# One layer on eight cores: head loads on two queues, router and adapter in one product, three banks under the first projections, low-rank columns inside the dense product

## The chip, the cores and the metric

The kernel runs on the 8 cores of one Trainium2 chip. Each core computes one sequence of a batch of eight; no core talks to another. The metric is the device time of the slowest core in microseconds (us), the median of three runs of the kernel before.

## The reference, cut to what matters

Each core has a sequence of 128 tokens with 512 features, all in fp32.

```python
# 1. conditioned projection: dense + top-2 of 8 low-rank experts
base   = x @ W.T                                   # 512 x 512
logits = x @ Wr.T + 5 * one_hot(language)          # 8 experts
topw, topi = top_k(logits, 2); weights = softmax(topw)
gates  = sum(one_hot(topi) * weights)
h      = x @ A.T                                   # 8 experts x 16 ranks = 128 columns
h1     = base + 2 * (h * gates) @ B
# 2. Mamba-2 block on h1: in-projection to 8192 gates, 8192 + 2048 conv channels, 128 dt
#    4-tap causal conv + silu, segment scan with decays, D skip, gate, group RMS norm,
#    out-projection 8192 -> 512;   x = x + block(h1)
# 3. second conditioned projection: dense + one of 5 low-rank adapters of rank 32
x2 = x @ W2.T + 0.5 * (x @ lora_A[label]) @ lora_B.T
# 4. FFN on x2: RMS norm, int8-like rounding of rows, gate/up (1376), silu, product,
#    rounding, down projection, all with weights rounded per row;  out = x + ffn
```

## The kernel before

Names in brackets are lines of kernel.py. TensorE is PE, VectorE DVE, ScalarE ACT, GpSimd POOL, and SP is the engine that issues nearly all transfers.

**Head.** SP issues the loads in this order: xT (256 KB), cwt in two halves (L320, 512 KB each, the dense weights of step 1), cat (L321, the adapter weights A), cbt (B), wdt (dt weights), then wq[0], wq[1] ... (L289, 1024 KB each: the in-projection weights of four 128-wide tiles). ACT issues crt (router, 16 KB), lang_id, label_id and two rows hrow (dt_bias and A_log). PE first runs 20 products on a tile of ones (L957, WARM_START), then the router's logits (L964, 8 columns, and L966 for the language bias), then 18 more products on ones (L957, WARM_LOAD), then the turn of hrow (L970) and the label's one-hot (L972), the dense product into four PSUM banks (L978), the adapter product (L984), the turned gates (L989), B (L994), dt (L1085). DVE meanwhile finds the two best experts and their gates in 13 short operations (L670 to L695). The result is hT, on which every later projection waits.

**Conv stretch.** Projections L1000 make one quad (four 128x128 tiles of 32 instructions in all) each. The first six quads of conv channels are numbered c = 0 to 5 (c 0 to 3 are B and C, 4 and 5 the first of x). project_conv(c) writes bank psH[c % 2]; ACT makes the first tap (L508) and DVE the other three (L722, 12 instructions), both from that bank; ACT applies silu; PE multiplies B by C (L1019, "gram"). A quad may start only when the taps of the quad two before are done, since it takes the same bank: `need(pe, taps_done, TD * (c - 1))`. Gates go to bank psG (project_gate).

**Rounds.** Then 16 rounds q = 0 to 15. Round q turns four tiles (L1039), projects conv quad q + 6, spreads decays (L1027), makes the scan product (L1048), projects gates q + 1 and adds the out-projection of round q - 1 (L1076). DVE scans, multiplies, gates; it also finds the row maxima of the FFN weights (L787), which POOL rounds and SP turns by transfers. wq has 6 buffers, wo (out-projection weights) 4.

**Tail.** After the last round PE turns the result (L1151), makes the 32 columns of the selected adapter as a product of its own (L1159, 4 k-steps), the dense product in two halves of 256 columns (L1166), each followed by its low-rank part (L1170). ACT squares each half (L623) for the RMS norm, DVE makes the mean square (L867), weights each half by rms_w (L872), and takes its maximum (L874); POOL takes the power -0.5. Then the rounding of x3 (ACT the low half, L628; DVE the high), gate and up products (L1194), and the down product in two halves of 256 (L1214). The weight scales of the FFN go through DRAM (L362) and come back spread over all partitions as gu_s (L365) and wd_s (L366); DVE waits for both before L901.

## Time and profile before

| | us |
|---|---|
| three runs | 274.07, 275.19, 276.20; median 275.19 |
| the profiled execution, device time | 276.29 |
| its slowest core, core 4, first to last instruction | 274.6 |
| its fastest core, core 5 | 269.7 |
| around the span (276.29 - 274.6) | 1.7 |
| PE busy on core 4 | 266.3 of 274.6 (97%) |
| DVE, ACT, POOL busy | 210.6, 132.2, 82.4 |
| moved by DMA | 74.37 MB, mean 271 GB/s |

The span runs from the first to the last instruction of a core. A busy PE is not a PE at its peak: it is also counted busy while it runs products on ones, and at either clock. Times inside the profile count from the start of the span of the core that the view names.

### The profile page before, as it was taken

The numbers are of one execution on the slowest core, as the hardware profiler recorded it, in microseconds if no ns is written. First come the engines' busy times: TensorE is split into PE (matmuls) and PEld (weight loads), VectorE is DVE, ScalarE is ACT, GpSimd is POOL, SyncE is SP. The second block draws the span as 40 slices with busy tenths as digits, with TensorE's granted clock in tenths as the row PEclk, the third lists the DMA queues.
The fourth block names the chain that finished last, engine by engine and source line by source line (L and its number), as shares of the span: only waits on it lengthen the run. The fifth ranks groups of instructions, "written<-read, shape, count | busy, mean of one in ns | idle before, by whom it ended". The sixth has DMA issues, their size and how long they took to land.

```text
span 274.6 us, 5093 instructions; the slowest of 8 cores (269.7 to 274.6 us)
## 1 busy us (share of the span) xinstructions
PE 266.3 (97%) x1895; PEld 210.1 (77%) x1897; DVE 210.6 (77%) x535; ACT 132.2 (48%) x274; POOL 82.4 (30%) x126
## 2 busy tenths in 40 slices
PE   8999899999999999999999999999999999999895
PEld 6799798988787878777787878787878777546444
DVE  2313789999799959887986989699969998633494
ACT  1017444876546357355735372636365556522220
POOL 1005241035343250508352223413360512200150
PEclk9999999999999999999999999999999999999999
DMA  6999999999999999999999999999999990405101
GB/s 101 357 302 345 320 347 322 347 333 322 297 308 291 310 309 315 260 364 303 318 338 269 301 316 371 316 368 312 361 320 329 369 236 8 153 0 199 54 1 38
DMA packets 30376, 74.37 MB, mean 271 GB/s; under 512 B 19715, under 2 KB 20143, under 8 KB 23439
## 3 DMA queue, kind: packets, MB, share of 16 engines
q1 hardware_dynamic: 30055, 73.82, 89.0%
q8 instruction: 15, 0.25, 0.4%
q0 software_dynamic: 144, 0.20, 0.3%
q14 instruction: 10, 0.08, 0.1%
q10 hardware_dynamic: 152, 0.02, 0.0%
HBM read 69.33 MB, written 0.37 MB: 254 GB/s over the span
## 4 chain that ended last, share of the span: by engine, by line
PE 89%; DVE 7%; ACT 2%; issue 1%; POOL 0%; DVEq 0%; ACTq 0%
PE psH L1000 22%; PE psG L1000 22%; PE psO L1076 18%; PE psY L1048 6%; DVE cv L722 3%; PE psS L1027 3%; PE psO L957 3%; PE psT L1039 3%; PE psH L1076 3%; PE psH L978 1%; ACT cv L508 1%; PE psH L1214 1%; PE psY L1166 1%; PE psS L1166 1%; DVE us L908 1%
## 5 line engine op out<-in xcount | busy, mean ns | idle before, releaser
L1000 PE MATMUL psH<-hT,wq 128*128 128x128 f32 x640 | 74.9, 275 | 1.8 <-DVE cv L722 1.8
L1000 PEld LDWEIGHTS psH<-hT,wq 128*128 128x128 f32 x640 | 73.0, 192 | 2.4 <-DVE cv L722 2.4
L722 DVE SCALAR_TENSOR_TENSOR cv<-psH,cw,cv 128x127 f32<-128x127 f32 (+2 forms) x240 | 63.1, 338 | 4.2 <-ACT cv L508 4.2
L1000 PE MATMUL psG<-hT,wq 128*128 128x128 f32 x512 | 61.4, 278 | 0.0
L1000 PEld LDWEIGHTS psG<-hT,wq 128*128 128x128 f32 x512 | 58.4, 192 | 3.2 <-issue 3.2
L508 ACT ACTIVATE cv<-psH,cb,cw 128x128 f32<-128x128 f32 x80 | 30.1, 457 | 55.1 <-PE psH L1000 55.1
L1076 PE MATMUL psO<-wo,xn 128*128 128x512 f32 x112 | 51.1, 598 | 0.0
L392 POOL TENSOR_TENSOR sq<-sq 128x256 f32<-128x256 f32 x15 | 11.8, 786 | 101.2 <-ACT sq L544 101.2
L737 DVE TENSOR_TENSOR_SCAN LM<-psS,keep_gt 128x512 f32<-128x512 f32 x32 | 37.2, 1203 | 0.0
L1076 PEld LDWEIGHTS psO<-wo,xn 128*128 128x128 f32 x112 | 20.1, 190 | 19.8 <-issue 15.2
L538 ACT ACTIVATE xn<-xg,ncol 128x128 f32<-128x128 f32 x64 | 20.4, 389 | 26.8 <-DVE xg L761 26.8
L446 POOL TENSOR_SCALAR raw<-raw,finv 128x512 f32<-128x512 f32 (+1 forms) x26 | 21.8, 850 | 15.9 <-DVE finv L791 15.9
L749 DVE TENSOR_TENSOR X<-psT,dts 128x512 f32<-128x512 f32 x16 | 11.0, 689 | 19.3 <-PE psT L1039 19.3
L531 ACT ACTIVATE LM<-LM 128x512 f32<-128x512 f32 x32 | 19.1, 625 | 13.2 <-DVE LM L737 13.1
L745 DVE TENSOR_TENSOR LM<-LM,G 128x512 f32<-128x512 f32 x32 | 23.5, 778 | 1.0 <-ACT LM L531 1.0
L787 DVE TENSOR_REDUCE fmax<-raw 128x2 f32<-128x1024 f32 (+1 forms) x15 | 19.8, 1317 | 0.0
L455 POOL TENSOR_SCALAR q_raw<-raw 128x1024 bf16<-128x1024 f32 (+1 forms) x15 | 17.4, 1157 | 6.2 <-DMA guT<-q_raw 5.3
L1048 PEld LDWEIGHTS psY<-LM,X 128*64 128x64 f32 x256 | 13.6, 136 | 6.8 <-issue 5.9
L755 DVE SCALAR_TENSOR_TENSOR y<-hs,dcol,psY 128x128 f32<-128x128 f32 x64 | 17.6, 335 | 1.2 <-PE psY L1048 1.2
L1048 PE MATMUL psY<-LM,X 128*64 128x128 f32 x256 | 17.5, 279 | 0.0
L519 ACT ACTIVATE hs<-cv 128x512 f32<-128x512 f32 x20 | 12.7, 635 | 2.0 <-DVE cv L722 1.9
L1039 PEld LDWEIGHTS psT<-ident,hs 128*128 128x128 f32 x64 | 7.8, 141 | 7.4 <-issue 7.4
(219 smaller groups left out, 255.8 us busy)
## 6 DMA issues: line engine op xcount, KB each, us to landing
wq<-in_w SPq DMA_DIRECT2D x36, 1024.0 KB, 10.9
wo<-out_w SPq DMA_DIRECT2D x16, 1024.0 KB, 13.8
raw<-w_gate_up SPq DMA_DIRECT2D x11, 512.0 KB, 15.0
raw<-w_down SPq DMA_DIRECT2D x4, 704.0 KB, 14.8
gu_s<-ws_dram SPq DMA_DIRECT2D x1, 1408.0 KB, 6.0
cwt<-cond_wt SPq DMA_DIRECT2D x2, 512.0 KB, 7.9
c2wt<-cond_wt SPq DMA_DIRECT2D x1, 1024.0 KB, 4.9
guT<-q_raw SPq DMA_TRANSPOSE x22, 14.8
```

The costliest lines, as they stand in the source:

```text
L446: last = nc.gpsimd.tensor_scalar(part, part, finv[:, u % RAW_SLOTS, i:i + 1], ROUND, ALU.mult, ALU.add)
L508: A(cv[c % 2][:, i, :], psH[c % 2][:, i * P:(i + 1) * P], ACT.Identity, bias=cb[:, n:n + 1], scale=cw[:, n, PAD:PAD + 1]).then_inc(conv_ba ...
L531: A(part, part, ACT.Exp).then_inc(exp_done, 1)
L538: A(xn[q % 2][:, i, :], xg[q % 2][:, i, :], ACT.Copy, scale=ncol[:, QT * q + i:QT * q + i + 1]).then_inc(xn_done, 1)
L722: V.scalar_tensor_tensor(cv[c % 2][:, i, back_:SEQ], psH[c % 2][:, i * P:i * P + SEQ - back_], cw[:, QT * c + i, k:k + 1], cv[c % 2][:, i, ...
L737: V.tensor_tensor_scan(LM[q % 2][:, half * QH // 2:(half + 1) * QH // 2, :].rearrange("p h t -> p (h t)"), psS[half][:], keep_gt[:].rearra ...
L745: V.tensor_tensor(LM[q % 2][:, heads, :], LM[q % 2][:, heads, :], G[:, heads, :], ALU.mult).then_inc(m_done, 1)
L755: V.scalar_tensor_tensor(y2[:, i, :], hs[(NBC + q) % 2][:, i, :], dcol[:, QT * q + i:QT * q + i + 1], psY[:, i * P:(i + 1) * P], ALU.mult, ...
L787: V.tensor_reduce(fmax[:, 0:n], data, AX.X, ALU.max, apply_absolute_value=True).then_inc(raw_stats, 1)
L1000: last = M(ps[:, t * P:(t + 1) * P], wq[i % W_SLOTS][:, k, t * P:(t + 1) * P], hT[:, k, :], start=k == 0, stop=k == KT - 1)
L1048: last = M(psY[HP * (h % 2):HP * (h % 2 + 1), h // 2 * P:(h // 2 + 1) * P], X[q % 2][:, h, :], LM[q % 2][:, h, :], start=True, stop=True)
L1076: last = M(out_bank(q)[:], xn[q % 2][:, i, :], wo[q % WO_SLOTS][:, i, :], start=q % 2 == 0 and i == 0, stop=q % 2 == 1 and i == QT - 1)
```

## The change

1. **Head loads.** cwt is loaded in four pieces, one per k-step, 0 and 2 from SP, 1 and 3 from ACT. The adapter weights are loaded by ACT, ahead of its cwt pieces, into columns 8 to 135 of a new tile wlow; label_id and hrow come after these on ACT's queue.
2. **Router and adapter in one product.** DVE copies crt into columns 0 to 7 of wlow; one product of 136 columns gives logits and h together, tokens on partitions. The gates come from MAX8 and MAX_INDEX; one DVE operation multiplies h by gates, and the product is turned, where before the gates were turned and multiplied afterwards.
3. **Warm-up counts.** WARM_START 20 to 26, WARM_LOAD 18 to 6.
4. **Order of the dense product.** k-step by k-step over four banks; the turn of the gated h sits inside the last k-step; hrow and label products move behind it, to bank psO.
5. **Three banks for the first conv quads** (psG, psH[0], psH[1], psG, psH[0], psH[1]); a quad waits for the taps of the quad three before. The first gate projection waits for the taps of c = 3.
6. **Tail.** The selected adapter's 32 columns stand in front of the dense weights in c2wt: one product of 352 columns and one of 192 replace the adapter product and two of 256. The low-rank columns are copied (DVE), turned (PE) and copied (ACT) before the low-rank parts. The mean square moves from DVE to POOL; ACT and DVE swap halves of x3; one small reduction of the second maximum is taken ahead of the last product; the down product splits 320 and 192.

```diff
-WARM_START, WARM_LOAD = 20, 18
+WARM_START, WARM_LOAD = 26, 6
+X2_COLS = ((0, 320), (320, DM - 320))
...
+        psV = [psG if c < NBC and c % 3 == 0 else psH[(c - 1) % 3 if c < NBC else c % 2] for c in range(NBC + NQ)]
...
             sy.dma_start(xT[:], x_t).then_inc(x_loaded, 16)
-            for half in range(2):
-                rows_ = slice(half * KT // 2, (half + 1) * KT // 2)
-                sy.dma_start(cwt[:, rows_, :], cond_wt[:, rows_, :]).then_inc(cwt_loaded[half], 16)
-            sy.dma_start(cat_[:], cond_at).then_inc(cat_loaded, 16)
+            for k in range(0, KT, 2):
+                sy.dma_start(cwt[:, k, :], cond_wt[:, k, :]).then_inc(cwt_loaded[k], 16)
...
             act.dma_start(crt[:], cond_rt).then_inc(crt_loaded, 16)
             act.dma_start(idi[:], row_of(lang_id)).then_inc(lang_loaded, 16)
+            act.dma_start(wlow[:, :, NE:], cond_at).then_inc(cat_loaded, 16)
+            for k in range(1, KT, 2):
+                act.dma_start(cwt[:, k, :], cond_wt[:, k, :]).then_inc(cwt_loaded[k], 16)
             act.dma_start(lab_i[:], row_of(label_id)).then_inc(label_loaded, 16)
...
-            A(lows[:], psS[1][:, 0:SEQ], ACT.Copy, scale=2.0).then_inc(low_copied, 1)
...
+            dve.wait_ge(crt_loaded, 16)
+            V.tensor_copy(wlow[:, :, 0:NE], crt[:]).then_inc(crt_put, 1)
...
+            V.max(rt["best"][:], logit).then_inc(route, 1)
+            V.tensor_tensor(st["diff"][:], rt["best"][:, 1:2], rt["best"][:, 0:1], ALU.subtract).then_inc(route, 1)
+            V.max_index(index8[:], rt["best"][:], logit).then_inc(route, 1)
+            V.tensor_copy(rt["place"][:], index8[:]).then_inc(route, 1)
...
+            V.scalar_tensor_tensor(gated[:], psS[0][:, NE:NE + P].rearrange("p (e r) -> p e r", e=NE), 2.0,
+                                   rt["gate"][:].unsqueeze(2).to_broadcast([P, NE, RC]), ALU.mult, ALU.mult
+                                   ).then_inc(gated_done, 1)
+            dve.wait_ge(label_loaded, 16)
+            V.tensor_copy(lab_f[:], lab_i[:]).then_inc(route, 1)
+            V.tensor_scalar(lab_row[:], ramp[0:1, 0:NL], lab_f[:], None, ALU.is_equal).then_inc(label_ready, 1)
+            dve.wait_ge(gated_turned, 1)
+            V.tensor_copy(Hg[:], psT[:, 0:SEQ]).then_inc(hg_done, 1)
...
+            pe.wait_ge(cat_loaded, 16)
+            pe.wait_ge(crt_put, 1)
             for k in range(KT):
-                M(psS[0][:, 0:NE], xT[:, k, :], crt[:, k, :], start=k == 0, stop=False)
+                M(psS[0][:, 0:NE + P], xT[:, k, :], wlow[:, k, :], start=k == 0, stop=False)
...
             keep_awake(WARM_LOAD)
+            def dense(k, banks):
+                pe.wait_ge(cwt_loaded[k], 16)
+                for o in banks:
+                    M(psC[o][:, 0:SEQ], cwt[:, k, o * P:(o + 1) * P], xT[:, k, :], start=k == 0, stop=False)
+            for k in range(KT - 1):
+                dense(k, range(KT))
+            dense(KT - 1, range(0, 2))
+            pe.wait_ge(gated_done, 1)
+            turn(psT[:, 0:SEQ], gated[:].rearrange("p e r -> p (e r)"), ident[:]).then_inc(gated_turned, 1)
+            dense(KT - 1, range(2, KT))
             pe.wait_ge(head_loaded, HEAD_LOADS)
...
             def project_conv(c, i):
-                need(pe, taps_done, TD * (c - 1))
-                project(i, psH[c % 2])
+                need(pe, taps_done, TD * (c - 2 if c <= NBC + 1 else c - 1))
+                project(i, psV[c])
             def project_gate(q):
+                if q == 0:
+                    pe.wait_ge(taps_done, TD * NBC)
...
+            V.tensor_copy(c2wt[:, :, 0:RL], lat_sel[:]).then_inc(lat_put, 1)
...
+            V.tensor_copy(low_tok[:], psX[0][:, 0:RL]).then_inc(low_kept, 1)
...
-            for k in range(KT):
-                if k == 2:
-                    pe.wait_ge(x1t_high, 1)
-                last = M(psS[1][0:RL, 0:P], lat_sel[:, k, :], x1t[:, k, :], start=k == 0, stop=k == KT - 1)
-            last.then_inc(lowt_ready, 1)
...
+            base(0, range(0, 2))
+            pe.wait_ge(x1t_high, 1)
+            base(0, range(2, KT)).then_inc(low_ready, 1)
+            base(1, range(0, 2))
+            pe.wait_ge(low_kept, 1)
+            turn(psT[0:RL, 0:P], low_tok[:], ident[:]).then_inc(lowt_ready, 1)
+            base(1, range(2, KT))
             pe.wait_ge(lowt_done, 1)
             low_rank(0)
-            base(1)
             low_rank(1)
```

The cut parts of the diff are the new names of tiles and semaphores, the removed routing steps, the moved mean square, the swapped halves of x3, and the 320 and 192 columns of the down product and of the output, all as told in point 6.

## Rows read from the trace of the kernel before

**Rows 1.** Cores view: span from first to last instruction, granted clock.

```profile
core 4: 274.6 us, clock 1.000
core 5: 269.7 us, clock 1.000
```

**Rows 2.** Chain that ended last on core 4, by time: start, us, what.

```profile
21.16 3.59 PE psH L1000 x32
...
24.83 1.51 ACT cv L508 x4
...
26.37 3.18 DVE cv L722 x12
...
29.59 3.85 PE psH L1000 x32
...
38.17 1.14 DVE fmax L787
...
55.95 1.02 PE psY L1048 x16
```

**Rows 3.** Timeline of TensorE in the head, core 4: start, us, line, instructions.

```profile
7.66 4.02 PE L957 MATMUL psO<-warm 128*128 128x256 bf16 x18
```

**Rows 4.** The same of core 5 (brackets: idle before, and what ended it).

```profile
6.02 2.14 PE L957 MATMUL psO<-warm 128*128 128x256 bf16 x18
9.35 0.19 PE L970 MATMUL psT<-ident,hrow 2*128 2x2 f32 x1 [1.19 <-DMA hrow<-a_log]
12.03 1.06 PE L984 MATMUL psS<-xT,cat 128*128 128x128 f32 x8
16.18 7.31 PE L1000 MATMUL psH<-hT,wq 128*128 128x128 f32 x64
```

**Rows 5.** The same of core 7.

```profile
10.86 2.04 PE L978 MATMUL psH<-xT,cwt 128*128 128x128 f32 x8
```

**Rows 6.** cwt on core 5: issues (ns each, first and last start), us to landing.

```profile
L320 SPq DMA_DIRECT2D cwt<-cond_wt x2: 419/420/422, 1.3 to 1.7; - x2
...
DMA to landing us min/median/max: 7.2/7.7/8.2
```

**Rows 7.** wq[1] on core 2, then wq[9] on core 4, the same view.

```profile
L289 SPq DMA_DIRECT2D wq<-in_w x1: 738/738/738, 7.2 to 7.2; - x1
...
DMA to landing us min/median/max: 13.4/13.4/13.4
...
L289 SPq DMA_DIRECT2D wq<-in_w x1: 328/328/328, 37.5 to 37.5; - x1
...
DMA to landing us min/median/max: 16.9/16.9/16.9
```

**Rows 8.** Timeline of VectorE on core 4: first and last step of routing.

```profile
8.20 0.15 DVE L670 MAX8 r_best<-psS 128x8 f32<-128x8 f32 x1
...
10.24 0.17 DVE L695 TENSOR_TENSOR r_gate<-r_gate,r_gate 128x8 f32<-128x8 f32 x1
```

**Rows 9.** Windows of core 4: busy us (instructions) per engine, granted clock, DMA share, GB/s.

```profile
26.37:54.93 28.56, 26.75 (x231) 25.58 (x230) 25.76 (x84) 16.54 (x33) 6.61 (x12) 1.00 0.99 336
```

**Rows 10.** Chain of core 4 in the tail.

```profile
248.84 1.03 PE psS L1159 x8
249.87 1.93 PE psY L1166 x8
251.80 0.62 PE psY L1170 x2
...
256.09 0.43 DVE fst L874
```

**Rows 11.** wd_s on core 7: issue and landing.

```profile
L366 SPq DMA_DIRECT2D wd_s<-ws_dram x1: 422/422/422, 247.4 to 247.4; - x1
...
DMA to landing us min/median/max: 11.0/11.0/11.0
```

**Rows 12.** Timeline of VectorE on core 7: the first use of the scales.

```profile
258.45 0.58 DVE L901 SCALAR_TENSOR_TENSOR gs<-psH,fst,gu_s 128x352 f32<-128x352 f32 x1 [1.53 <-DMA wd_s<-ws_dram]
```

More of the change, by code:

```diff
@@ L116, in build @@
         ramp = sb("ramp", [P, NE], F32)
-        down = sb("down", [P, NE], F32)
+        index8 = sb("index8", [P, NE], U32)
         cw = sb("cw", [P, NCONV, TAPS], F32)
@@ L140, in build @@
         xT = sb("xT", [P, KT, SEQ], F32, in_wo)
-        cat_ = sb("cat", [P, KT, P], F32, in_wo)
+        wlow = sb("wlow", [P, KT, NE + P], F32, in_wo)
         cwt = sb("cwt", [P, KT, DM], F32, in_wo)
         cbt = sb("cbt", [P, DM], F32, in_wo)
-        rt = {n: sb("r_" + n, [P, NE], F32) for n in "best key1 key2 taken left gate1 gate2 gate".split()}
-        st = {n: sb("s_" + n, [P, 1], F32) for n in "diff k1 k2 e den w1 w2".split()}
-        gexp = sb("gexp", [P, NE, RC], F32, in_LM)
+        rt = {n: sb("r_" + n, [P, NE], F32) for n in "best place gate1 gate2 gate".split()}
+        st = {n: sb("s_" + n, [P, 1], F32) for n in "diff e den w1 w2".split()}
         warm = sb("warm", [P, 2 * P], BF16)
-        lows = sb("lows", [P, SEQ], F32, in_LM)
+        gated = sb("gated", [P, NE, RC], F32, in_LM)
         Hg = sb("Hg", [P, SEQ], F32, in_LM)
@@ L367, in _ @@
             for half in range(2):
-                cols = slice(half * DM // 2, (half + 1) * DM // 2)
+                cols = slice(X2_COLS[half][0], sum(X2_COLS[half]))
                 sy.wait_ge(out_done, half + 1)
@@ L379, in _ @@
                            allow_small_or_imprecise_dtypes=True).then_inc(consts, 1)
-            nc.gpsimd.iota(down[:], pattern=[[-1, NE]], base=NE, channel_multiplier=0,
-                           allow_small_or_imprecise_dtypes=True).then_inc(consts, 1)
+            nc.gpsimd.memset(lang_row[:], 0.0).then_inc(consts, 1)
             pool.wait_ge(consts, 2)
@@ L969, in _ @@
+            dense(KT - 1, range(2, KT))
             pe.wait_ge(head_loaded, HEAD_LOADS)
-            turn(psT[:, P:P + 2], hrow[:], ident[0:2, 0:2])
+            turn(psO[:, 3 * P:3 * P + 2], hrow[:], ident[0:2, 0:2])
             pe.wait_ge(label_ready, 1)
-            M(psT[:, P + 2:P + 2 + NL], keep_src[0:1, :], lab_row[:], start=True, stop=True).then_inc(label_done, 1)
-            def dense(half, banks):
-                pe.wait_ge(cwt_loaded[half], 16)
-                for o in banks:
-                    for k in range(half * KT // 2, (half + 1) * KT // 2):
-                        M(psC[o][:, 0:SEQ], cwt[:, k, o * P:(o + 1) * P], xT[:, k, :], start=k == 0, stop=False)
@@ L980, in _ @@
-            dense(0, range(KT))
-            dense(1, range(0, 1))
-            pe.wait_ge(cat_loaded, 16)
-            for k in range(KT):
-                last = M(psS[1][:, 0:SEQ], cat_[:, k, :], xT[:, k, :], start=k == 0, stop=k == KT - 1)
-            last.then_inc(low_done, 1)
-            dense(1, range(1, 2))
-            pe.wait_ge(gexp_done, 1)
-            pe.wait_ge(dt_act, 1)
-            turn(psT[:, 0:SEQ], gexp[:].rearrange("p e r -> p (e r)"), ident[:]).then_inc(gt_done, 1)
-            dense(1, range(2, KT))
+            M(psO[:, 3 * P + 2:3 * P + 2 + NL], keep_src[0:1, :], lab_row[:], start=True, stop=True).then_inc(label_done, 1)
@@ L1153, in _, with base, low_rank @@
                     last.then_inc(x1t_ready, 1)
[L1154 to L1172 removed]
+            pe.wait_ge(lat_put, 1)
+            pe.wait_ge(adapter_loaded, ADAPTER_LOADS)
+            def base(half, ks):
+                a, m = X2_COLS[half]
+                for k in ks:
+                    cols = slice(0, RL + m) if half == 0 else slice(RL + a, RL + a + m)
+                    last = M(psX[half][:, 0:m + (0 if half else RL)], x1t[:, k, :], c2wt[:, k, cols], start=k == 0,
+                             stop=half == 0 and k == KT - 1)
+                return last
+            def low_rank(half):
+                a, m = X2_COLS[half]
+                at = 0 if half else RL
+                M(psX[half][:, at:at + m], lowt[:], lbt[:, a:a + m], start=False, stop=True,
+                  skip_group_check=half == 0).then_inc(x2_ready, 1)
+            pe.wait_ge(x1t_low, 1)
+            base(0, range(0, 2))
[5 more added lines that the diff above has]
+            base(1, range(2, KT))
             pe.wait_ge(lowt_done, 1)
             low_rank(0)
[L1175 removed]
             low_rank(1)
@@ L1213, in _ @@
                     for k in range(a, b):
-                        last = M(psH[half][:, 0:DM // 2], q2t[:, k, :], wdT[:, k, half * DM // 2:(half + 1) * DM // 2],
+                        last = M(psH[half][:, 0:X2_COLS[half][1]], q2t[:, k, :], wdT[:, k, X2_COLS[half][0]:sum(X2_COLS[half])],
                                  start=n == 0 and k == a, stop=n == 2 and k == b - 1)
```

157 lines of the change are left out of this document (67 added, 90 removed).

## Prediction

> **What bounds the kernel now.** I read the cores view first, since the time is that of the slowest core. The cores differ by 4.9 us, 269.7 to 274.6, and the granted clock column says 1.000 for both ends [rows 1]. Then the chain of core 4: it is a PE chain except in the first conv quads, where ACT and DVE stand in it [rows 2]. I call T0 the start of the first projection from hT. It is 21.16 on core 4 [rows 2] and 16.2 to 16.3 on core 5 [rows 4] (the chain puts it 0.16 behind the timeline). What is left behind T0 is 274.6 - 21.16 = 253.4 on core 4 and 269.7 - 16.34 = 253.4 on core 5. So the whole spread arises before T0, and T0 of the worst core is what the kernel pays.
>
> Why T0 differs: the same 18 products on ones took 4.02 us on core 4 and 2.14 on core 5 [rows 3, 4]. That is the 1.2 GHz level against 2.4, though the clock column says full on both; durations decide. On core 4 the clock did not rise in the first 20 products nor in the next 18; on core 5 it rose during the first 20. Core 7 shows the other danger: its clock had risen, PE then stood idle for the hrow rows, and 8 dense instructions took 2.04 us, half speed again [rows 5], where full speed is 0.112 each (3.59 / 32 [rows 2]).
>
> Core 5 also shows a wait on a transfer, 1.19 us for hrow [rows 4]; and cwt landed 7.2 to 8.2 after its issue, at 8.4 and 9.9 [rows 6].
>
> **Part 1, T0.** With the clock up, PE's own path is short. The joint product replaces the router and the adapter product (1.06 us [rows 4]), which leaves the time behind the weights. Its weights are the second 256 KB or so in a stream that had cwt's first 512 KB landed at 8.4; I estimate 7.0 (5.5 to 8.5), and logits 1.3 later, at 8.3. From MAX8 to the last gate DVE took 10.41 - 8.20 = 2.2 us in 13 short steps [rows 8]. Six go (about 0.15 each, -0.9), two come (+0.4, MAX_INDEX not shown before: as MAX8 at 0.15, or up to twice that), and the 128x128 gating adds 0.3. The gated h is ready at 8.3 + 2.0 = 10.3. Dense pieces land one by one; all four, wlow and xT are 1.5 MB, as much as before up to cat. cbt's bytes now mix in, so the last piece lands at 10.5 to 11.8. Behind it PE has the last k-step (8 x 0.112 = 0.9), turn, hrow, label and B (0.1 + 0.35 + 0.9) and dt (0.9): T0 = 11.8 + 3.2 = 15.0 at the latest, at full clock. But wq[0] and wq[1] land no sooner. wq[1] of core 2 landed at 7.2 + 13.4 = 20.6 [rows 7], which holds the second quad to a T0 of 20.6 - 3.6 = 17.0. The bytes ahead of it stay as they are. So the late end is the stream: 16.0 to 17.0 on the worst core. I take **16.7**, a gain of 21.2 - 16.7 = **4.5 us** on the slowest core. Core 4's case goes because the first run of products grows by 6 x 4.02 / 18 = 1.3 us at half clock, to 7.0. The rise of core 5 came inside such a run; a longer one without the 8-column router product in it leaves fewer cores out. This hides nothing if it fails: then T0 stays near 19 to 21.
>
> A row here and a rule: cwt's two issues took 0.42 us each and landed 7.2 to 8.2 later [rows 6], so the split of issues can save about 0.4 of 8. The Trainium skill (DMA: Bandwidth & Descriptors, "Issuing engines are not separate DMA queues") says that issuing from several engines saves only the time of issue, since the same 16 DMA engines carry all. By it the title item is worth 0.4 us, by the sum nothing; the trace agrees so far.
>
> Label and hrow are now behind three large loads on ACT's queue. They landed by 9.35 on core 5 [rows 4]; 1 to 2 us later is still 11.4, and PE asks for them only behind the last dense piece, at 12 or so. I cost it at nothing; without that cover it is up to 1 us before T0, and wq[1] is behind it.
>
> **Part 2, three banks.** Before, quad c = 2 starts at 29.59, when the taps of c = 0 end (29.55), 8.4 behind T0, though PE was done with c = 1 at T0 + 7.2 [rows 2]. With the third bank PE runs on. I laid the stretch out with row durations: quad 3.6, four ACT taps 1.51, DVE taps 3.17, the row maxima at 38.17 with their two small steps 1.5. DVE's taps begin at T0 + 5.2 (26.37 - 21.16). DVE had 25.76 us of work in the 28.56 us from there to the X of round 0 (54.93) [rows 9], so 2.8 us of idle is all that this edit can take on DVE: X no earlier than T0 + 31.0. Laid out with its waits it comes to T0 + 32.1, as the taps of c = 1 wait for ACT (0.4) and the mask for the gram. PE's own order gives quads to 23.0, gram and spread to 24.1, gates to 27.8, turn and quad 6 to 31.9, spread to 32.4. The scan product starts at T0 + 32.4 instead of T0 + 34.8 (55.95): **-2.3 us** (between 0, if the loads hold PE, and -2.8, DVE's idle). What is late next is DVE, 0.3 behind being the bound.
>
> **Loads in the first rounds.** wq[9] landed at 37.5 + 16.9 = 54.4 on core 4 [rows 7], and PE will want it near 16.7 + 37.6 = 54.3; before it was T0 + 40. The core's rate was already 336 GB/s [rows 9], so an earlier issue brings little: **+0.3** (0 to +1.5).
>
> **Part 3, tail.** Before, adapter product 1.03, two dense halves of 1.93, two low-rank parts of 0.62: 6.1 us, next to ends of 256 columns [rows 10]. A 256-column instruction is 1.93 / 8 = 0.24 and a 128-column one 0.112, so 352 columns are 0.31 by their line and 192 are 0.18: 8 x 0.31 + 8 x 0.18 + turn 0.15 + low-rank 1.1 = 5.2. That is -0.9 on the path; the copies of the low-rank columns lie beside base(1), with 0.5 us to spare. But ACT and DVE now start on 320 columns at the end, so only about -0.6 arrives at the second maximum (256.5 [rows 10]). x3 swap and the down split bring some -0.3. The copy of the adapter's columns into c2wt (0.2 on DVE) lies under x1t's turn; with that cover gone it costs 0.2. Against it, the scales: wd_s of core 7 took 11.0 us and DVE waited 1.5 for it [rows 11, 12]. On such a core what is gained ahead of L901 is lost, and it is 0.5 later than on core 4. With the cores in step now, the slowest has even chances to be one. I take **-0.6** (-1.0 to +0.3).
>
> **The sum.** -4.5 - 2.3 + 0.3 - 0.6 = -7.1. The profiled execution goes from 276.3 to 269.2 (span 267.5, 1.7 around it); that execution was 1.1 above the median, so against the median 275.19 - 7.1 = **268.1 us**.
>
> **Rivals.** (a) **The clock falls in the new gap.** Between the first run and the joint product PE stands idle 0 to 2.8 us; of 18 products behind it 6 are left. Core 7 shows such a fall [rows 5]. Then joint and dense product, 2 x 1.8 at full, cost about 3 us more on some core: T0 19.5, time 268.1 + 2.8 = 270.9. For it: the slowest of eight counts. Against it: PE has dense work as soon as pieces land, and T0 has slack up to 16.7 from loads. The Trainium skill (TensorE: Matmul & The Clock Gate, "Part 1: The HAM clock gate") holds the cost of a cold start under 1% of a typical span; by that the clock item would end at 2.7 us and the time at 269.9. (b) **The loads hold PE.** The three-bank gain is a wait for wq instead: -2.3 becomes -0.5 with +1 in the rounds, 270.6. For it: 336 GB/s and wq[1] at 20.6. (c) **The warm-up does nothing**: some core stays at 1.2 GHz to T0 21. Then -2.3 + 0.3 - 0.6, or 272.6. (d) **Slower.** A core is still at 1.2 GHz when its projections begin; each quad costs 3.6 us more. With T0 at 21 it takes two such quads to pass the time before, 275.2 + 7.2 - 2.6 = 279.8. No row of before shows a projection at half clock, all 64 of core 5 run 0.112.
>
> **How the numbers follow.** Forecast 0.60, (a) 0.17, (b) 0.10, (c) 0.08, (d) 0.05. Within 1% (2.75 us) is about what a measurement of this kernel can't tell from no change; only part of (c) lies above 272.4. Faster by over 1%: 0.60 + 0.17 + 0.10 + 0.02 = 0.89; within 1%: 0.06; slower: 0.05. The range takes the forecast's ends, T0 16.0 and -2.8 in the stretch and -1.0 in the tail (265.7, with the run's own spread 265.5), up to (a) and (b) with a half microsecond on top, 271.5. (c) and (d) are left out.
>
> **What would show it.** T0 of all eight cores between 15 and 17.5, with the 26 products ending before 7.1; the wait ahead of quad 0 or 1 put down to wq; quads 0 to 2 back to back at 3.6 us; the scan product of round 0 at T0 + 32.4; a tail of 26.3 us or a little less from x1t on core 4's pattern, with or without a wait on wd_s. Wrong would be the forecast if T0 differs by 3 us between cores again, if PE waits for wq in the rounds, or if DVE's X comes after T0 + 33.

## The result, and the profile after

| | before | after |
|---|---|---|
| median, same chip (20 and 22 executions) | 274.80 us | 276.82 us |
| ratio | | 1.0069, 95% interval 1.0045 to 1.0092 |
| profiled execution, its slowest core | 276.29, 274.6 (core 4) | 276.55, 274.7 (core 2) |
| start of the first projection, T0, of the eight cores | 16.2 to 21.0, median 18.1 | 18.8 to 24.3, median 21.5 |
| T0 to the first scan product | 34.88 | 32.28 (cores 1 and 2: 33.32, 32.58) |
| scan product to the turned result, x1t | 192.3 to 192.4 | 192.32 |
| x1t to the end | 26.2 to 26.3 (cores 6 and 7: 26.6, 27.0) | 25.5 to 25.7 |

In some executions the cores of one die or of both ran at a lower granted clock and the time was longer (two of before here, 297.8 and 320.4 us); these are left out, here and in the experiments.

The change made the kernel 0.7% slower, where I had forecast 2.6% faster. The four lower rows are worked out from the starts of these instructions in each core's timeline. Everything behind T0 got shorter by 3.3 us on most cores (2.6 and 0.7), and T0 got later: by 3.3 us on the slowest core (21.0 to 24.3), by 3.5 us in the median of the cores. In the two profiled executions this cancels, 274.6 against 274.7. The medians differ by 2.0 us all the same, since the profiled execution of before is 1.5 us above its median and that of after 0.3 us below. Cores view of after, a slow and a quick core, against [rows 1]:

```profile
core 1: 270.0 us, clock 0.992
core 2: 274.7 us, clock 0.981
```

The chain of core 2 (start, us, what), against [rows 2]:

```profile
1.25 5.42 PE psO L954 x26
6.67 6.00 issue
12.68 2.15 PE psS L962 x8
...
56.96 1.02 PE psY L1043 x16
```

"issue" is here a wait of 6.00 us that the profile can put down to nothing. The tile view of wlow says what it was: the adapter weights, issued at 1.8, land 10.8 later, at 12.6.

```profile
L552 ACTq DMA_DIRECT2D wlow<-cond_at x1: 663/663/663, 1.8 to 1.8; - x1
...
DMA to landing us min/median/max: 10.8/10.8/10.8
```

Timeline of TensorE on core 2 (in brackets the idle time before, and what ended it), against [rows 3, 4]:

```profile
12.68 2.15 PE L962 MATMUL psS<-wlow,xT 128*128 128x136 f32 x8 [6.00 <-issue]
14.76 0.81 PE L964 MATMUL psS<-lang_row,keep_src 1*128 1x136 f32 x2
15.51 1.46 PE L954 MATMUL psO<-warm 128*128 128x256 bf16 x6
16.76 1.06 PE L971 MATMUL psH<-xT,cwt 128*128 128x128 f32 x4
...
20.93 0.61 PE L971 MATMUL psH<-xT,cwt 128*128 128x128 f32 x4
...
24.31 3.74 PE L993 MATMUL psG<-hT,wq 128*128 128x128 f32 x32
27.89 3.74 PE L993 MATMUL psH<-hT,wq 128*128 128x128 f32 x32
31.46 0.27 PE L1089 MATMUL psO<-ident,t_sp 128*128 128x128 f32 x1
31.57 3.74 PE L993 MATMUL psH<-hT,wq 128*128 128x128 f32 x32
...
48.05 0.60 PE L1022 MATMUL psS<-rows,pick 48*128 48x512 bf16 x2 [0.23 <-DMA rows<-seg_rows]
```

Four dense instructions take 1.06 us at 16.76 and 0.61 at 20.93: half clock and full clock. Below it the third bank does its work: three quads follow one another, which before had a stop ahead of the third. The windows view of core 2 over these stretches (busy us of PE, PEld, DVE, ACT, POOL, then the granted clock, the DMA share, GB/s):

```profile
6.67:12.68 6.01, 0.01 (x2) 0.03 (x1) 0.00 (x0) 0.00 (x0) 0.00 (x0) 0.75 1.04 374
12.68:24.31 11.63, 11.63 (x68) 10.67 (x69) 3.21 (x18) 0.99 (x5) 0.00 (x0) 0.69 1.00 322
```

TensorE did nothing for 6.0 us, the granted clock went from 1 to 0.5 inside that time (mean 0.75), and the stretch behind it, joint product, dense product, B and dt, ran at a mean of 0.69.

The tail of core 2, timeline of TensorE and of VectorE, against [rows 10]: eight instructions of 352 columns, eight of 192, and the second maximum ends at 256.8, 7.6 behind x1t (249.2), where core 4 of before needed 8.2 (248.3 to 256.5).

```profile
249.74 2.60 PE L1158 MATMUL psY<-c2wt,x1t 128*128 128x352 f32 x8 [0.17 <-ACT x1t L621]
252.19 0.81 PE L1158 MATMUL psS<-c2wt,x1t 128*128 128x192 f32 x4
...
256.47 0.35 DVE L872 TENSOR_REDUCE fst<-x 128x1 f32<-128x192 f32 x1
```

### The profile page after: what moved, and what is told of

It reads as the page before. It is cut to its first block, busy times and chain, and to the rows that moved or that the text cites. A ratio compares the mean times of both kernels' runs of the same rounds, so it can differ in the third digit from the quotient of the medians.

```text
span 274.7 us, 5051 instructions; the slowest of 8 cores (270.0 to 274.7 us)
## 1 busy us (share of the span) xinstructions
PE 262.0 (95%) x1876; PEld 206.5 (75%) x1876; DVE 207.9 (76%) x533; ACT 131.8 (48%) x273; POOL 82.5 (30%) x127
## 4 chain that ended last, share of the span: by engine, by line
PE 83%; DMA 5%; DVE 4%; issue 3%; POOL 2%; ACT 1%; DVEq 0%; POOLq 0%; ACTq 0%
PE psG L993 22%; PE psH L993 18%; PE psO L1071 18%; PE psY L1043 6%; PE psS L1022 3%; DMA rows<-seg_rows 3%; PE psT L1034 3%; PE psH L1071 3%; DMA seg_rows<-parts 2%; PE psO L954 2%; PE psY L1158 1%; PE psH L971 1%; PE psS L962 1%; PE psH L1216 1%; DVE us L905 1%
## 5 line engine op out<-in xcount | busy, mean ns | idle before, releaser
L993 PE MATMUL psG<-hT,wq 128*128 128x128 f32 x576 | 68.9, 278 | 0.0
L993 PEld LDWEIGHTS psG<-hT,wq 128*128 128x128 f32 x576 | 65.7, 192 | 3.2 <-issue 2.8
L993 PE MATMUL psH<-hT,wq 128*128 128x128 f32 x576 | 67.2, 275 | 0.0
L993 PEld LDWEIGHTS psH<-hT,wq 128*128 128x128 f32 x576 | 65.7, 192 | 0.0
L721 DVE SCALAR_TENSOR_TENSOR cv<-psH,cw,cv 128x127 f32<-128x127 f32 (+2 forms) x216 | 56.8, 338 | 0.7 <-ACT cv L511 0.7
L511 ACT ACTIVATE cv<-psH,cb,cw 128x128 f32<-128x128 f32 x72 | 27.1, 456 | 51.9 <-PE psH L993 51.9
L1071 PEld LDWEIGHTS psO<-wo,xn 128*128 128x128 f32 x112 | 20.1, 190 | 19.8 <-issue 14.3
L541 ACT ACTIVATE xn<-xg,ncol 128x128 f32<-128x128 f32 x64 | 20.4, 389 | 26.3 <-DVE xg L760 26.3
L534 ACT ACTIVATE LM<-LM 128x512 f32<-128x512 f32 x32 | 19.2, 626 | 10.9 <-DVE LM L736 10.8
L744 DVE TENSOR_TENSOR LM<-LM,G 128x512 f32<-128x512 f32 x32 | 21.0, 699 | 1.0 <-ACT LM L534 1.0
L786 DVE TENSOR_REDUCE fmax<-raw 128x2 f32<-128x1024 f32 (+1 forms) x15 | 19.8, 1317 | 0.0
L754 DVE SCALAR_TENSOR_TENSOR y<-hs,dcol,psY 128x128 f32<-128x128 f32 x64 | 17.6, 335 | 1.2 <-PE psY L1043 1.2
L522 ACT ACTIVATE hs<-cv 128x512 f32<-128x512 f32 x20 | 12.7, 635 | 2.5 <-DVE cv L721 2.4
## 6 DMA issues: line engine op xcount, KB each, us to landing
wq<-in_w SPq DMA_DIRECT2D x36, 1024.0 KB, 10.4
raw<-w_down SPq DMA_DIRECT2D x4, 704.0 KB, 15.3
cwt<-cond_wt ACTq DMA_DIRECT2D x2, 256.0 KB, 12.7
```

What stands on the lines that cost most here:

```text
L511: A(cv[c % 2][:, i, :], psV[c][:, i * P:(i + 1) * P], ACT.Identity, bias=cb[:, n:n + 1], scale=cw[:, n, PAD:PAD + 1]).then_inc(conv_base, 1)
L534: A(part, part, ACT.Exp).then_inc(exp_done, 1)
L541: A(xn[q % 2][:, i, :], xg[q % 2][:, i, :], ACT.Copy, scale=ncol[:, QT * q + i:QT * q + i + 1]).then_inc(xn_done, 1)
L721: V.scalar_tensor_tensor(cv[c % 2][:, i, back_:SEQ], psV[c][:, i * P:i * P + SEQ - back_], cw[:, QT * c + i, k:k + 1], cv[c % 2][:, i, bac ...
L744: V.tensor_tensor(LM[q % 2][:, heads, :], LM[q % 2][:, heads, :], G[:, heads, :], ALU.mult).then_inc(m_done, 1)
L754: V.scalar_tensor_tensor(y2[:, i, :], hs[(NBC + q) % 2][:, i, :], dcol[:, QT * q + i:QT * q + i + 1], psY[:, i * P:(i + 1) * P], ALU.mult, ...
```

## The experiments

Twelve kernels were run in three groups. "First" and "last" below are the smallest and the largest T0 of the eight cores of the profiled execution. Ratios are to the kernel before on the same chip. Runs 1 to 4, 5 to 8 and 9 to 12 shared a chip each, so that runs of different groups, and after, are compared through before. The ratios of runs 5 and 6 rest on two executions of before, those of 9 to 11 on four. Runs 7, 8 and 12 have too few executions for an interval and are read by the cores of their profile.

| run | wlow arrives at (issue + landing) | T0 first, last | T0 less start of the joint product | ratio (95%) |
|---|---|---|---|---|
| after | 8.5 to 12.6 | 18.8, 24.3 | 10.3 to 11.7 | 1.0069 (1.0045 to 1.0092) |
| 1 head alone | 8.8 to 13.1 | 20.1, 25.5 | 11.0 to 12.4 | 1.0176 (1.0106 to 1.0246) |
| 2 banks and tail | | 16.1, 20.9 | | 0.9943 (0.9895 to 0.9990) |
| 3 long rows | 7.5 to 10.6 | 17.2, 22.5 | 9.6 to 12.1 | 0.9944 (0.9925 to 0.9963) |
| 4 wlow on SP | 6.9 to 11.4 | 16.7, 23.4 | 8.9 to 12.3 | 0.9952 (0.9913 to 0.9992) |
| 5 gap filled | 8.3 to 13.7 | 19.1, 24.4 | 8.2 to 13.7 | 1.001 (0.9918 to 1.0102) |
| 6 pieces on SP | 10.3 to 12.1 | 21.5, 23.9 | 11.0 to 12.0 | 1.003 (0.9976 to 1.0084) |
| 7 ones first, old head | | 15.3, 18.8 | | one run, 272.17 |
| 8 tail alone | | 15.3, 21.0 | | none |
| 9 no idle, old head | | 16.4, 18.0 | | 0.9807 (0.9759 to 0.9855) |
| 10 new head mended | 4.2 to 5.3 | 15.1, 16.5 | 8.2 to 9.2 | 0.9828 (0.9747 to 0.9908) |
| 11 gap filled, pieces on SP | 10.0 to 11.5 | 19.1, 19.8 | 8.2 to 8.3 | 0.9912 (0.9868 to 0.9956) |
| 12 banks alone | | 15.1, 18.6 | | two runs, 271.23 and 272.25 |

### 1 and 2: the parts of the change

Run 1 is the kernel before with the new head only, run 2 is before with the three banks and the tail only.

> The kernel before with the head of the change alone (two queues, joint product, warm-up counts 26 and 6, new order of the dense product); conv banks and tail as before. Theory A, the head costs what the rest gains: the start of the first projection (T0) is 19 to 24 us on the eight cores as in the changed kernel, 34.9 us from T0 to the first scan product as before, and the time 278.5 us, 1.2% above before. Rival C, the head is not to blame and three banks and tail bring nothing outside one profile: 276 to 277 us.

> The kernel before with the three conv banks and the new tail alone; head as before. Theory A: T0 16 to 21 as before, first scan product at T0 + 32.3 in place of 34.9, the tail 0.8 us shorter: 275.1 - 2.6 - 0.8 = 271.7 us, unless the rows that come back through DRAM hold the first spread (then 272 to 273). Rival C: 275 us.

Measured: the head alone is 281.16 us, 1.8% slower and 2.7 above what I expected, with T0 up to 25.5 and everything behind T0 as before (34.9, 26.2 to 26.3). Banks and tail are 274.16, 0.6% faster by the ratio; the stretch is 32.5 to 33.4 and the tail 25.5 to 25.8. So the parts behind T0 do what the diff says, and the head takes it back. But run 2 was worth only 1.6 us (0.3 to 2.9 by its interval), not 3.3. Its profile shows where the rest went. On core 4, the slowest (T0 20.9), the stretch is 33.4 and not 32.3, as TensorE waits 1.03 us for the rows of decays (rows<-seg_rows). The cores that start early wait for wq in the rounds: core 3 (T0 16.7) lost 4.6 us between scan product and x1t, of which 2.4 are direct waits for wq, core 7 (16.8) lost 3.0, and core 4 nothing. So they end at 271.8 and 270.9, close to core 4. Timeline of TensorE on core 3 of run 2:

```profile
186.48 3.81 PE L1007 MATMUL psH<-hT,wq 128*128 128x128 f32 x32 [0.33 <-DMA wq<-in_w]
200.55 3.81 PE L1007 MATMUL psH<-hT,wq 128*128 128x128 f32 x32 [1.06 <-DMA wq<-in_w]
```

The slowest core there is still core 4, at 272.2, as its 38 products on ones all ran at half clock, as in the kernel before.

### 3 and 4: the weights of the joint product

```diff
# 3: router and adapter together in one tensor, rows of 2176 bytes, still on ACT's queue
-            act.dma_start(wlow[:, :, NE:], cond_at).then_inc(cat_loaded, 16)
+            act.dma_start(wlow[:], cond_at).then_inc(cat_loaded, 16)
# 4: the load as in the change (runs of 512 bytes), but on SP right behind xT
             sy.dma_start(xT[:], x_t).then_inc(x_loaded, 16)
+            sy.dma_start(wlow[:, :, NE:], cond_at).then_inc(cat_loaded, 16)
```

> The changed kernel with router and adapter weights side by side in DRAM, so that wlow is loaded from ACT's queue in one piece of 2176 bytes a partition instead of four of 512 (the copy of the router's columns falls away). Theory A1, the short packets make the load late: it lands at 6.5 to 8 instead of 8.5 to 12.7, T0 of the worst core is 19, the time 272. Rival A2, the second queue is served late whatever its packets: landing, T0 and time as in the changed kernel, 276.8.

> The changed kernel with the adapter weights loaded from SP right behind xT, still in pieces of 512 bytes. A2 (the second queue is served late): it lands at 6 to 8, as the first dense piece did in the changed kernel, worst T0 19, time 272. A1 (packets): it lands at 8.5 or later, time 276 or more, and the dense pieces of SP behind it are later too.

In run 3 DVE's copy of the router's columns falls away too.

Measured: each moves the arrival by about 1 us (mean of the cores 10.2 in after, 9.2 in run 3, 9.1 in run 4), and each makes the kernel about 1.2% faster than after, compared through before. So an earlier arrival does shorten the time. Neither edit brings it to where I had it, at 7.0, and neither of the two expectations came as written: the arrival is later than 6 to 8, the worst T0 22.5 and 23.4 and not 19.

### 5, 6 and 11: the gap and the second queue, apart and together

```diff
# 5 and 11
-WARM_START, WARM_LOAD = 26, 6
+WARM_START, WARM_LOAD = 70, 6
# 6 and 11
-            for k in range(0, KT, 2):
+            for k in range(KT):
                 sy.dma_start(cwt[:, k, :], cond_wt[:, k, :]).then_inc(cwt_loaded[k], 16)
...
-            for k in range(1, KT, 2):
-                act.dma_start(cwt[:, k, :], cond_wt[:, k, :]).then_inc(cwt_loaded[k], 16)
```

> The changed kernel with 70 ones-products in the first run instead of 26, nothing else: TensorE works without a break until about 12.0 us (26 end at 6.7, and 44 more take 2.14/18 = 0.12 us each at the full clock), where the adapter weights land at 8.5 to 12.7. Theory (two causes: late weights, and a clock that falls in the gap behind the ones-products): the product of router and adapter starts at 12.0 to 12.7 on every core, takes 1.2 us rather than the 2.15 of the changed kernel, the dense product runs at the full clock from its start, and the first round starts 8.0 to 8.8 us behind the joint product (in the changed kernel 10.3 to 11.6): at 20.2 to 21.5 on all cores, the slowest core 3 us earlier than in the changed kernel; time about 273.5 (ratio to before 0.990 to 0.998). Rival (only the landings count, the clock does nothing): the first round 10.3 to 11.6 us behind the joint product as before, at 22.3 to 24.3 on all cores, time 276.5 or above.

> The changed kernel with all four pieces of the dense weights on SP in their order, so that ScalarE's queue carries only the adapter weights (in runs of 512 bytes) and the small rows: the title's first item undone. Theory (the adapter weights are late for their short runs and for what all queues load together, not for the pieces behind them): they land as in the changed kernel, 6.6 to 10.8 us behind their issue, the slowest core's first round starts at 23 to 25, time 275.5 to 278 (ratio to before 1.000 to 1.012). Rival (the pieces of the dense weights on the same queue delay them): they land 1.5 to 3 us sooner, the first rounds start at 18 to 21.5, and the time falls to 273 to 274.5.

> The changed kernel with 70 ones-products in the first run and all pieces of the dense weights on SP: the fourth corner beside the two runs that did one of these each (70 products: joint product 1.2 us long, but the dense product waited up to 2.6 us for a piece on ScalarE's queue and first rounds at 19 to 24.4; pieces on SP: no wait for a piece, but all at half clock, first rounds at 21.5 to 23.9, always 11.2 to 12.0 behind the joint product). Theory (the two causes lie one under the other, and each alone hides the other's gain): first rounds 8.7 us behind the joint product, which starts at 11 to 12.5, so at 19.7 to 21.3 on all cores; spans 270 to 271.8, time 272.5 to 274 (ratio to before 0.990 to 0.996). Rival (they are one cause): first rounds at 22 to 24 still, time 275.5 to 277.

Run 5: the 70 products end at 10.4 to 11.4, at most 2.5 us of idle time are left, and the joint product took 1.09 to 1.17 us on every core, where in after six cores needed 2.15; the six products on ones behind it took 0.83 on six cores, the full clock. That part of the theory holds. T0 did not follow, which I had not expected, for two reasons. On cores 2, 3, 4 and 7 TensorE waits 0.5 to 2.6 us for a piece of cwt on ACT's queue. On cores 0 and 5 it waits for no piece, but wlow lands at 12.8 and 13.1, TensorE stands idle for 2.50 and 2.39 us before the joint product, and part of the work behind is at half clock (9.9 us to T0). Core 6 stood idle for 2.44 us and ran on at the full clock. Core 7, timeline of TensorE:

```profile
10.71 1.09 PE L962 MATMUL psS<-wlow,xT 128*128 128x136 f32 x8
...
18.28 0.93 PE L971 MATMUL psH<-xT,cwt 128*128 128x128 f32 x4 [2.62 <-DMA cwt<-cond_wt]
...
24.40 1.79 PE L993 MATMUL psG<-hT,wq 128*128 128x128 f32 x10
```

The same core's cwt view (issues on each queue, then from issue to landing): the piece issued at 3.2 took 15.0 us.

```profile
L554 ACTq DMA_DIRECT2D cwt<-cond_wt x2: 450/532/613, 2.6 to 3.2; - x2
...
DMA to landing us min/median/max: 4.4/7.6/15.0
```

And the 2.62 us of waiting cost twice: what stands behind them runs at half clock again, 6.1 us from there to T0 (18.28 to 24.40).

Run 6: wlow lands 8.5 to 10.2 behind its issue, not sooner than in after (6.6 to 10.8), so the pieces behind it on its queue don't delay it; no dense piece is late; and from the joint product into the dense one it is the half clock again, core 2:

```profile
11.91 2.15 PE L960 MATMUL psS<-wlow,xT 128*128 128x136 f32 x8 [5.41 <-issue]
...
15.99 1.06 PE L969 MATMUL psH<-xT,cwt 128*128 128x128 f32 x4
...
23.74 2.51 PE L991 MATMUL psG<-hT,wq 128*128 128x128 f32 x21
```

Run 11 has both edits: 8.2 to 8.3 us from the joint product to T0 on all eight cores, T0 19.1 to 19.8, spans 269.7 to 271.3, 0.9% faster than before. Core 2:

```profile
11.54 1.17 PE L960 MATMUL psS<-wlow,xT 128*128 128x136 f32 x8 [0.73 <-issue]
...
13.72 0.61 PE L969 MATMUL psH<-xT,cwt 128*128 128x128 f32 x4
...
19.79 3.74 PE L991 MATMUL psG<-hT,wq 128*128 128x128 f32 x32
```

Its last k-step of the dense product starts at 16.41, so that it needs 3.4 us to T0 where core 7 of run 5 needed 6.1.

So the two causes lay one under the other. With the pieces on SP, filling the gap takes the way from the joint product to T0 from 11.0 to 12.0 us (run 6) to 8.2 to 8.3 (run 11) and the last T0 from 23.9 to 19.8. With the gap filled, moving the pieces to SP takes the last T0 from 24.4 (run 5) to 19.8. On core 2 of after the clock is worth 11.6 - 8.2 = 3.4 us: its pieces landed at 15.2 and 16.0, and a head at full clock would have wanted the last one 4.9 us behind the joint product as in run 11, at 17.6.

### 7, 9 and 10: the two heads without idle time

```diff
# 7 (old head, banks and tail of the change)
-WARM_START, WARM_LOAD = 20, 18
+WARM_START, WARM_LOAD = 38, 0
# 9 (the same)
+WARM_START, WARM_LOAD = 38, 14
# 10 (the changed kernel)
-WARM_START, WARM_LOAD = 26, 6
+WARM_START, WARM_LOAD = 40, 6
...
             sy.dma_start(xT[:], x_t).then_inc(x_loaded, 16)
+            sy.dma_start(wlow[:], cond_at).then_inc(cat_loaded, 16)
+            for k in range(KT):
                 sy.dma_start(cwt[:, k, :], cond_wt[:, k, :]).then_inc(cwt_loaded[k], 16)
```

In run 10 the router's rows stand in the same tensor as the adapter's (as in run 3), so ACT loads no weights at all.

> The kernel before with the convolution's banks and the tail of the change, its old head, and its 38 ones-products all in the first run (38 and 0 for 20 and 18), so that the low activity of the router product (8 columns) and of the two small products no longer lies between two runs. Theory (which stretch of the head the clock rises in hangs on unbroken work ahead of it): the full clock comes on every core by 8 us, the router product starts at 7.5 to 8.5, the old half-clock cores (first round at 19 to 21) come down to 16 to 18, and the time is 271 to 273.5 (ratio to before 0.982 to 0.993). Rival 1 (where the clock rises is chance per core): some cores still start the first round at 19 to 21, time 273.5 to 275. Rival 2 (an early first round is given back, since the weight loads hold TensorE in the rounds: in the version with banks and tail alone cores 3 and 7 lost 4.6 and 3.0 us so): the first rounds start early, the rounds lengthen from 192.3 to 194 to 197 us on these cores, time 272 to 274.5.

> The version with all ones-products first (old head, banks and tail of the change), with 14 more of them behind the router product (38 and 14 for 38 and 0), 1.7 us at 0.12 us each: in that version TensorE waited 0.8 to 2.35 us there for the small rows on cores 3 and 5, the dense product then ran at half clock for 3.5 us, and these cores started the first round at 18.8 while the others started it at 15.3 to 16.7. Theory (every idle stretch in the head costs itself and a half-clock stretch behind it): no core waits, the dense product runs at the full clock on all, first rounds at 15.8 to 17.2 on all eight cores, and of what the early ones gain 1 to 2 us go back in the rounds; spans 267 to 269.5, time 270 to 271.5 (ratio to before 0.980 to 0.987). Rival (which core has the low clock is chance): two or three cores still at 18 to 19, spans to 270.5, time 272 to 273.

> The changed kernel's head mended in three places: router and adapter weights lie together as rows of 2176 bytes and come on SP right behind xT, the four pieces of the dense weights come on SP behind them, and the first run has 40 ones-products (until about 8.4 us). Theory: the weights of the joint product arrive by 7 to 9.5 us, hardly any idle time is left before it, it and the dense product run at the full clock, so that the first round starts 8.7 us behind it: at 17 to 18.5 on every core; stretch and tail as in the changed kernel (32.3 and 25.6), spans 268 to 270.5, time 270.5 to 272.5 (ratio to before 0.983 to 0.991), level with the old head or 1 us behind it, as a product that waits for 256 KB more than xT can't start earlier. Rival (the weights land late on the SP queue too, as in the run with short rows there, at 7 to 11.4): two or three cores start the first round at 20 to 23, time 274 to 276.

Run 7: on all cores the clock rises within the first run (38 products in 5.6 to 7.25 us), and five of them start the first round at 15.3 to 16.7. No core is at half clock up to 16 us any more, here or in run 9, so it isn't chance (rival 1). Rival 2 came in part: three of the early cores lost 1.1 to 2.3 us in the rounds. The late ones, cores 0, 3 and 5 at 18.6 to 18.8, show what can follow a short stop. Core 3 waits 2.35 us for hrow, and from the dense product to T0 it needs 8.1 us (10.63 to 18.75), where core 4, which had not waited, needs 6.5 (8.78 to 15.27):

```profile
10.29 0.19 PE L977 MATMUL psT<-ident,hrow 2*128 2x2 f32 x1 [2.35 <-DMA hrow<-a_log]
10.34 0.36 PE L979 MATMUL psT<-lab_row,keep_src 1*128 1x5 f32 x2
10.63 2.04 PE L985 MATMUL psH<-xT,cwt 128*128 128x128 f32 x8
12.47 1.06 PE L985 MATMUL psG<-xT,cwt 128*128 128x128 f32 x4
```

Run 9 puts 14 products on ones (1.70 us) into that place. The same instructions on its core 3:

```profile
9.30 1.70 PE L964 MATMUL psO<-warm 128*128 128x256 bf16 x14
10.94 0.22 PE L977 MATMUL psT<-ident,hrow 2*128 2x2 f32 x1
...
11.31 1.16 PE L985 MATMUL psH<-xT,cwt 128*128 128x128 f32 x8
12.31 0.61 PE L985 MATMUL psG<-xT,cwt 128*128 128x128 f32 x4
...
17.80 2.40 PE L1007 MATMUL psG<-hT,wq 128*128 128x128 f32 x20
```

The eight spans then lie between 267.4 and 268.1, and the time is 270.30, 1.9% faster than before (1.5 to 2.4): with 14 more throw-away products the slowest core of the profiled execution is 2.3 us quicker (270.4 to 268.1). Run 10 gives the same with the new head: 270.56, spans 266.8 to 268.6. Core 2 of run 10:

```profile
7.20 1.09 PE L956 MATMUL psS<-wlow,xT 128*128 128x136 f32 x8
...
9.42 0.71 PE L965 MATMUL psH<-xT,cwt 128*128 128x128 f32 x4
...
15.92 3.84 PE L987 MATMUL psG<-hT,wq 128*128 128x128 f32 x32 [0.17 <-DMA wq<-in_w]
20.59 3.84 PE L987 MATMUL psH<-hT,wq 128*128 128x128 f32 x32 [0.83 <-DMA wq<-in_w]
```

The brackets show what is next. T0 of run 10 is 1.3 to 1.5 us earlier than that of run 9 (15.1 to 16.5 against 16.4 to 18.0), but seven of its cores wait for wq at one of the first three quads, 0.2 to 1.2 us at a time, and the spans come out alike. So the merged product itself has brought nothing that these runs show, and with both heads mended the loads of wq stand behind them.

Here wlow lands 2.9 to 4.0 us behind its issue, at 4.2 to 5.3 and not at 7 to 9.5 as I expected, where run 4, issued at the same moment on the same queue, had 5.6 to 10.1. The DMA view of the two in the window 2.0 to 4.5 us shows how they differ (queue, packets, MB, share). Run 4, core 5, then run 10, core 5:

```profile
q1 hardware_dynamic: 310, 0.35, 68.7%
```

```profile
q1 hardware_dynamic: 311, 0.59, 112.6%
```

As many packets, but 1.1 KB each on average in the one and 1.9 in the other. xT and the whole of wlow (0.53 MB) are through by 4.5 us in run 10; in run 4 hardly more than xT is. And behind 4.5 us comes a hole. The DMA view of the first 12 us in 40 slices, busy tenths and GB/s, of core 2 of after:

```profile
DMA  0000009389999940129724988999999999999798
GB/s 0 0 0 0 0 0 55 82 207 348 297 358 314 239 154 34 12 60 125 85 101 131 256 283 299 381 391 389 384 454 369 457 401 469 387 435 404 268 418 358
```

and of core 2 of run 10:

```profile
DMA  0000009289897499015677999998799999999999
GB/s 0 0 0 0 0 0 157 41 335 414 305 399 183 144 177 41 0 14 41 41 123 184 239 246 246 246 287 294 300 396 410 464 423 423 437 410 451 444 423 373
```

From 4.5 to 6.3 us neither moves more than 125 GB/s. What is through by then is there at about 5, what is not comes from 6 on, most of it at 8 to 13. Most cores of all kernels, before among them, have such a hole, most of it between 3.6 and 7 us; cores 1, 3 and 4 of after have it later, from about 8 to 11. Its cause wasn't tried. That the short rows lost their place in run 4 and the long ones kept it in run 10 is read from these rows; a run with short rows and one queue alone wasn't made.

### 8 and 12: tail and banks, each alone

> The kernel before with the change's tail alone (low-rank columns in the dense product, the mean on GpSimd, the split at 320 columns). Theory: from the turned activations' eviction to the end 25.5 to 25.7 us rather than 26.2 to 26.3, nothing else moves, so 274.4 to 274.7 (ratio to before 0.9970 to 0.9985). Rival (what the tail saves is lost at the wait for the scales' load): 26.2 again, ratio 0.999 to 1.001.

> The kernel before with the third and fourth bank for the convolution's first rounds alone. Theory: from the first round to the scan product 32.3 to 33.6 us instead of 34.9, the tail 26.2 as before, and part of the gain given back by waits for weight pieces in the rounds on the cores that start early; the slowest cores gain 2 us: time 273 to 274 (ratio to before 0.992 to 0.996). Rival (the loads hold the rounds anyway, on all cores): no gain, ratio 0.998 to 1.002.

Tail alone: from x1t to the end 25.5 to 25.8 on the six cores at the full granted clock, and 34.9 ahead as before; its time can't be judged. Banks alone: the stretch 32.3 to 33.2, the tail 26.2 to 26.4, two executions at 271.23 and 272.25 beside four of before at 274.44 to 276.30. That is more than the 2 us I had expected, but in its profiled execution the latest T0 is 18.6, where before had 21.0, so a part of it is luck in the head.

## Why the prediction was wrong

**T0, the step that failed.** I had the adapter weights at 7.0 ("5.5 to 8.5") and T0 16.7 on the worst core. They arrived at 8.5 to 12.6. I had sized it from cwt's first half, 512 KB landed at 8.4 [rows 6], as bytes in one stream. That left out that the load shares with another queue, that it comes in runs of 512 bytes, and that it falls into the stretch in which hardly anything moves. Run 10 changes the rows, the queue and the queue's rivals at once and brings the arrival to 4.2 to 5.3; the rows alone or the queue alone bring about 1 us (runs 3 and 4), and how the rest divides isn't shown. Core 2, in numbers: start of the joint product +5.7 (12.7 for 7.0); 11.6 us from there to T0 where run 11 needs 8.2, +3.4; less 1.5 of slack that I had in between (16.7 - 7.0 = 9.7, not 8.2). 5.7 + 3.4 - 1.5 = 7.6 = 24.3 - 16.7.

**The gap.** This is rival (a), the clock that falls in the new gap, to which I gave 0.17. Its mechanism is the right one and its price too ("about 3 us more", measured 3.4). But I had worked out its gap as 0 to 2.8 us from the same early landing, where core 2 had 6.00, so it ended at T0 19.5. I had written that PE "has dense work as soon as pieces land": it hasn't, as the joint product stands ahead of the dense one in program order and waits for the later transfer. Before, the router product needed only 16 KB beside xT and began at 4.8 to 5.5, and the adapter product came behind the dense product's first half. Merging two products gave the first the arrival time of the second. Core 7 of before, where a stop for hrow was followed by 2.04 us for eight instructions [rows 5], had shown me what can follow a stop.

The 26 products ended by 7.0, as forecast. What they brought was lost behind them. Rivals (b), (c) and (d) did not come in after: nothing waited for wq, and no quad ran at half clock (3.74 us each). Rival (b) does come once T0 is early: in run 10 PE waits up to 1.21 us for wq at the second quad, at 20 to 20.6, where the forecast had wq[1] land.

**A page against the trace.** The windows of core 2 show 6.0 us of idle TensorE, a granted clock that fell to 0.5 in it, and 0.69 as the mean of the next 11.6. The Trainium skill (TensorE: Matmul & The Clock Gate, "Part 1: The HAM clock gate") puts the cost of the rise from the low clock below 1% of a typical span. Here, where the clock rose, fell in a gap and had to rise again, the second time alone cost 3.4 of 274.7, 1.2%, and that on the slowest of eight cores; the measurement decides.

**Two queues.** I gave the split of the loads nothing, and run 6 against after agrees (1.003 and 1.0069, and the intervals overlap). It is not harmless, though: with the gap filled the last T0 is 24.4 with the split and 19.8 without (runs 5 and 11; ratios 1.001 and 0.9912, the intervals overlap by a little). On core 2 of after, from 6 to 8 us, the DMA view has for SP's queue and then for ACT's

```profile
q1 hardware_dynamic: 190, 0.35, 48.5%
q10 hardware_dynamic: 303, 0.16, 31.1%
```

ACT's queue got more packets and less than half of the bytes, as its packets are 0.53 KB. The Trainium skill (DMA: Bandwidth & Descriptors, "Queues, rings and completion order") says that each DMA engine takes turns between the queues by the packet. These rows fit that in part: the load of short runs gets the smaller part of the bytes, however early it is wanted, but the packets don't come out even, 303 to 190. Run 5's piece with 15.0 us is the other side of the split. That sharing between the queues is what delayed it is argued from these rows.

**The stretch: right.** Forecast T0 + 32.4, measured 32.28 on six cores (-2.6 for -2.3). What was late next is not DVE, as I had it, but on some cores the load of the decay rows (rows<-seg_rows): 0.23 us of waiting on core 2 and 0.98 on core 1 (32.58 and 33.32), and up to 1.5 in runs 7, 9 and 10. In run 10 the stretch is 32.8 to 33.9, and there most of the rest is the wait for wq.

**The rounds: +0.3 by forecast, 0 measured.** For a reason that isn't in the forecast: T0 was late. In run 2, with T0 as early as I had it, four cores (T0 16.1 to 17.7) lost 0.9 to 4.6 us; of the five waits for wq in the rounds of the two worst (cores 3 and 7), four are at 159 to 201 us, far behind the first rounds where I looked for them. But runs 9 and 10, which start about as early, lost at most 0.5 and 1.1 there, within what I forecast. What sets the size isn't shown.

**The tail: right.** -0.6 by forecast, -0.7 to -0.8 measured; wd_s, which had held cores 6 and 7 of before, held none. That is luck: it held core 5 of run 5 for 2.1 us and three cores of run 11 for 0.9 to 1.8, with the same tail.

**hrow and label at nothing: right**; they stood behind the dense product and nothing waited. In the old head the same wait costs up to 4 us (run 7, core 3: 2.35 and 1.6).

**The sum.** With T0 of run 10 (16.5 at the latest), 32.8 to 33.9, 192.3 to 193.4 and 25.6, the span is 266.8 to 268.6, and my forecast span was 267.5. The kernel that the terms describe is run 10, not the change, and there too the slowest core is 1.1 us longer: the waits for wq and the decay rows come on top. By the ratio run 10 is 1.7% faster than before, not 2.6%. Three slips of the prediction change nothing in this: routing has 14 short steps on DVE, not 13; the low end of the range comes out at 266.2 from its own terms (T0 16.0, -2.8, -1.0), not 265.7; and the 269.9 given with the 2.7 us of rival (a) does not follow, as 2.7 in place of 2.8 makes 270.8.

## What to carry to other kernels

Before two products are merged, list when each operand arrives: the merged product starts at the latest of them, and all that stands behind it in program order waits too. Expect an idle stretch of TensorE near the start to cost twice, once as itself and once as half-clock work behind it, and fill it with throw-away products up to the arrival (run 9), or, which these runs did not try apart, move the waiting instruction behind work that is ready. Put the transfer that is wanted first in the same queue as its rivals, ahead of them and in long rows; run 10 did all of this at once, and half of it (runs 3 and 4) brought little.

## What the runs showed of the hardware

- The head's transfers have a hole, on most cores at 4 to 7 us. 256 KB issued ahead of it land 3 to 4 us behind the issue (xT, or wlow in run 10), most of those that don't get through before it 5 to 15.
- A stop's length doesn't decide alone whether the clock falls behind it: in run 7 stops of 0.61, 0.80 and 2.35 us (cores 0, 5, 3) were followed by half-clock work, stops of 0.76 and 1.39 (cores 1, 7) were not. In run 5 a stop of 2.39 (core 5) was, one of 2.44 (core 6) was not.
- The granted clock of the records reads 1.00 for the first 6 us of core 2 of after, while its 26 products took 0.21 us each, against 0.12 at the full clock. It shows a fall, but not that the clock has yet to rise: go by durations.
- 20 and 18 products on ones with the 8-column router product between them left core 4 of run 2 at half clock up to 16.6 us; 38 in one run had every core at the full clock by 8.5 (runs 7 and 9).
- An early start of the rounds can be paid for with waits for weights, some of them 140 to 185 us later: up to 4.6 us in run 2, 2.3 in run 7, but 1.1 in run 10. What makes the difference is open.
